# Two tables of 1,250 rows more looked up by one-hot products, and the gathers in groups of eight, four or two tables

### What does this kernel compute?

```python
e = jnp.stack([tbl_0[ids[:, 0]], tbl_1[ids[:, 1]], ..., tbl_25[ids[:, 25]]], axis=1)
combined = jnp.concatenate([e, r_dense_x[:, None, :]], axis=1)          # 512 x 27 x 128
interact = jnp.einsum('bfd,bgd->bfg', combined, combined)
z = interact[:, _TRIU_I, _TRIU_J]                                       # 512 x 351
h = jnp.concatenate([z, r_dense_x], axis=1)                             # 512 x 479
h = jnp.maximum(h @ W_top1 + b_top1, 0.0)                               # 479 x 512
h = jnp.maximum(h @ W_top2 + b_top2, 0.0)                               # 512 x 256
y = h @ W_top3                                                          # 256 x 1
```

### What does the change do?

The first two of the seven tables of 1,250 rows are looked up by one-hot products as well, in ten looks each, nine of whose one-hots are VectorE's. Fourteen tables are left to the gathers. They are gathered in groups: eight tables for 16 samples, four tables for 32 samples, or two tables for 64 samples are 128 rows. A round is 64 samples and takes 1 + 2 + 4 = 7 gathers, so 56 in all. A round is turned and emptied in two units, of three and of four gathers; eight units, which are two tiles, are turned between the lookups. The calls behind the lookups stand in a new order, written out, and there are five calls of `keep_busy` where there were seven. The last tile's last round is turned as four gathers of 16 samples. The layers are unchanged.

```diff
-HOT_ROWS = min(ROWS)
-HOT_TABLES = [f for f in range(TABLES) if ROWS[f] == HOT_ROWS]
+SMALL, NEXT = 1000, 1250
+HOT_TABLES = [f for f in range(TABLES) if ROWS[f] == SMALL] + [f for f in range(TABLES) if ROWS[f] == NEXT][:2]
 HOT = len(HOT_TABLES)
-LOOKS = 8
+LOOKS = [-(-ROWS[f] // P) for f in HOT_TABLES]
+MAX_LOOKS = max(LOOKS)
+DVE_LOOKS = [n - 1 for n in LOOKS]
+DVE_LOOKED = [sum(DVE_LOOKS[:j]) for j in range(HOT + 1)]
 COLD_TABLES = [f for f in range(TABLES) if f not in HOT_TABLES]
 COLD = len(COLD_TABLES)
 ORDER = COLD_TABLES + HOT_TABLES + [TABLES]
 DENSE_SLOT = TABLES
-SAMPLES = P // COLD
-GATHERS = BATCH // SAMPLES
-BLOCK = 4
-ROUNDS = GATHERS // BLOCK
+EIGHT, FOUR, TWO = slice(0, 8), slice(8, 12), slice(12, 14)
+ROUND_SAMPLES = 64
+ROUNDS = BATCH // ROUND_SAMPLES
 TILE_ROUNDS = ROUNDS // TILES
-ROUND = BLOCK * SAMPLES // GROUP
+EIGHTS, FOURS = ROUND_SAMPLES // 16, ROUND_SAMPLES // 32
+GATHERS = ROUNDS * (1 + FOURS + EIGHTS)
+ROUND_GATHERS = GATHERS // ROUNDS
+FIRST_FOUR, FIRST_EIGHT = ROUNDS, ROUNDS * (1 + FOURS)
+UNITS = 2 * ROUNDS
+ROUND = ROUND_SAMPLES // GROUP
 HALF_SUB = SUB // 2
 REACH = TABLES // 2
 WIDE = FEATS + REACH
@@ -36,12 +48,11 @@
 HID1, HID2 = 512, 256
 N1 = HID1 // P
 BUFS = 2
-DVE_LOOKS = 7
-HALF = LOOKS // 2
-TURN_AFTER = {2: 0, 3: 1, 4: 2, 6: 3, 7: 4, 8: 5, 9: 6}
+HALF = 4
+TURN_AFTER = {2: 0, 3: 1, 5: 2, 6: 3, 7: 4, 8: 5, 9: 6, 11: 7}
 EARLY = len(TURN_AFTER)
-W1_AFTER = 4
+W1_AFTER = 6
...
+            for r in range(ROUNDS):
+                k = ROUND_GATHERS * r
+                gather(k, r, rows_in[2 * r])
+                for n in range(FOURS):
+                    gather(k + 1 + n, FIRST_FOUR + FOURS * r + n, rows_in[2 * r])
+                for n in range(EIGHTS):
+                    gather(k + 1 + FOURS + n, FIRST_EIGHT + EIGHTS * r + n,
+                           rows_in[2 * r + 1] if r < ROUNDS - 1 else last_rows_in[n])
...
+            turn(0)
+            turn(1)
+            layer3(0)
+            layer3(1)
+            turn(2)
+            layer3(2)
...
-            def empty_block(r):
-                act.wait_ge(blocks_up, r + 1)
-                nc.scalar.copy(*block(r)).then_inc(act_blocks, 1)
+            def empty_unit(u):
+                act.wait_ge(units_up, u + 1)
+                bank = block_ps[u % 2]
+                if u % 2 == 0:
+                    nc.scalar.copy(samples_of(u, TWO), turned_rows(bank, 0, 1, TWO))
+                    last = nc.scalar.copy(samples_of(u, FOUR), turned_rows(bank, 1, FOURS, FOUR))
+                else:
+                    last = nc.scalar.copy(samples_of(u, EIGHT), turned_rows(bank, 0, EIGHTS, EIGHT))
+                last.then_inc(units_emptied, 1)
...
             pack(0)
             back(0)
-            empty_block(EARLY)
             layer1(0)
-            for t in range(1, LAST):
-                r = TILE_ROUNDS * (t + 1)
-                empty_block(r)
-                pack(t)
-                empty_block(r + 1)
-                back(t)
-                layer1(t)
-                empty_block(r + 2)
-                if t < LAST - 1:
-                    empty_block(r + 3)
-            for n in range(0, BLOCK, 2):
+            empty_unit(8)
+            empty_unit(9)
+            pack(1)
+            back(1)
+            empty_unit(10)
+            layer1(1)
+            empty_unit(11)
+            empty_unit(12)
+            empty_unit(13)
+            pack(2)
+            back(2)
+            layer1(2)
+            empty_unit(14)
...
-            def turn_block(r):
-                pe.wait_ge(rows_in[r], 16 * BLOCK)
-                if r >= 2:
-                    pe.wait_ge(act_blocks, r - 1)
-                for n in range(BLOCK):
-                    last = nc.tensor.transpose(block_ps[r % 2][:, P * n:P * (n + 1)], emb[:, BLOCK * r + n, :],
-                                               ident[:, :])
-                last.then_inc(blocks_up, 1)
+            def turn_unit(u):
+                gathers = EIGHTS if u % 2 else 1 + FOURS
+                first = ROUND_GATHERS * (u // 2) + (1 + FOURS if u % 2 else 0)
+                pe.wait_ge(rows_in[u], 16 * gathers)
+                if u >= 2:
+                    pe.wait_ge(units_emptied, u - 1)
+                for n in range(gathers):
+                    last = nc.tensor.transpose(block_ps[u % 2][:, P * n:P * (n + 1)], emb[:, first + n, :], ident[:, :])
+                last.then_inc(units_up, 1)
...
-            def gram_round(r):
-                t, q = divmod(r, TILE_ROUNDS)
-                pe.wait_ge(act_blocks, r + 1)
-                if q == 0 and t >= 2:
+            def gram_part(t, quarter):
+                u = 2 * (TILE_ROUNDS * t + quarter // 2) + 1
+                pe.wait_ge(units_emptied, u + 1)
+                if quarter == 0 and t >= 2:
                     pe.wait_ge(turned_ready, 2 * (t - 1))
-                products(t, range(ROUND * q, ROUND * (q + 1))).then_inc(grams_up, 1)
+                products(t, range(SUB // 4 * quarter, SUB // 4 * (quarter + 1))).then_inc(grams_up, 1)
...
             for j in range(HOT):
                 look_up(j)
                 if j in TURN_AFTER:
-                    turn_block(TURN_AFTER[j])
+                    turn_unit(TURN_AFTER[j])
             pe.wait_ge(look_emptied, HOT)
             pe.wait_ge(dense_placed, 1)
             pe.wait_ge(gram_blank, 1)
             pe.wait_ge(weights_in, 16 * (K1 + 1))
-            for r in range(EARLY):
-                gram_round(r)
+            for quarter in range(4):
+                gram_part(0, quarter)
                 keep_busy()
+            gram_part(1, 0)
+            keep_busy()
+            gram_part(1, 1)
             back(0)
             layer1(0)
-            turn_block(EARLY)
+            gram_part(1, 2)
+            gram_part(1, 3)
+            turn_unit(8)
+            turn_unit(9)
             layer2(0)
-            gram_round(EARLY)
-            for t in range(1, LAST):
-                r = TILE_ROUNDS * (t + 1)
-                turn_block(r)
-                gram_round(r)
-                turn_block(r + 1)
-                back(t)
-                gram_round(r + 1)
-                layer1(t)
-                turn_block(r + 2)
-                layer2(t)
-                gram_round(r + 2)
-                if t < LAST - 1:
-                    turn_block(r + 3)
-                    gram_round(r + 3)
+            gram_part(2, 0)
+            back(1)
+            gram_part(2, 1)
+            turn_unit(10)
+            layer1(1)
+            turn_unit(11)
+            layer2(1)
+            gram_part(2, 2)
+            turn_unit(12)
+            gram_part(2, 3)
+            turn_unit(13)
+            gram_part(3, 0)
+            back(2)
+            gram_part(3, 1)
+            layer1(2)
+            turn_unit(14)
+            layer2(2)
...
+            for n in range(EIGHTS):
                 pe.wait_ge(last_rows_in[n], 16)
-                nc.tensor.transpose(last_block_ps[n][:, 0:P], emb[:, GATHERS - BLOCK + n, :],
+                nc.tensor.transpose(last_block_ps[n][:, 0:P], emb[:, GATHERS - EIGHTS + n, :],
                                     ident[:, :]).then_inc(last_blocks_up, 1)
-            for n in range(BLOCK):
+            for n in range(EIGHTS):
                 if n % 2 == 0:
                     pe.wait_ge(act_last_blocks, n // 2 + 1)
                 else:
                     pe.wait_ge(dve_last_blocks, n // 2 + 1)
-                j = ROUND * (TILE_ROUNDS - 1) + (ROUND // BLOCK) * n
-                last = products(LAST, range(j, j + ROUND // BLOCK))
-            last.then_inc(grams_up, 1)
+                j = ROUND * (TILE_ROUNDS - 1) + LAST_ROUND * n
+                last = products(LAST, range(j, j + LAST_ROUND))
+            last.then_inc(grams_up, 2)
```

More of the change, by code:

```diff
@@ L61, in sem @@
             return ctx.enter_context(nc.semaphore(name))
-        row_of = sb("row_of", [P, LOOKS])
+        row_of = {n: sb(f"row_of_{n}", [P, n]) for n in sorted(set(LOOKS))}
         hot_ids_all = sb("hot_ids_all", [P, HOT, BATCH], i32)
[L66 to L72, removed]
+        table = [sb(f"table{v}", [P, MAX_LOOKS, DIM]) for v in range(BUFS)]
+        table_hi = [sb(f"table_hi{v}", [P, MAX_LOOKS, DIM], f32r) for v in range(BUFS)]
+        table_lo = [sb(f"table_lo{v}", [P, MAX_LOOKS, DIM], f32r) for v in range(BUFS)]
+        onehot = [sb(f"onehot{v}", [P, MAX_LOOKS, BATCH], f32r) for v in range(BUFS)]
+        ids_sb = sb("ids_sb", [P, GATHERS + 3], i32)
         rows_at = sb("rows_at", [P, GATHERS], i32)
@@ L91, in tower @@
         ident = sb("ident", [P, P])
-        block_ps = [ps(f"block_ps{k}", [P, BLOCK * P]) for k in range(2)]
+        block_ps = [ps(f"block_ps{k}", [P, BATCH]) for k in range(2)]
         gram_ps = [ps(f"gram_ps{k}", [P, 2, BATCH]) for k in range(2)]
-        back_ps = ps("back_ps", [P, BLOCK, P])
-        mlp_ps = ps("mlp_ps", [P, BLOCK, P])
+        back_ps = ps("back_ps", [P, N1, P])
+        mlp_ps = ps("mlp_ps", [P, N1, P])
```

(87 more changed lines are left out.)

41 lines of the change are left out of this document (20 added, 21 removed).

### What did one profiled run look like?

How to read it: one execution, slowest core, us unless ns; L and a number is a source line. 1 busy time by engine, 2 the same in 40 slices (tenths; PEclk the granted TensorE clock), 3 DMA queues, 4 the chain that set the end, 5 groups by cost and what they waited for, 6 DMA issues and landing times.

```text
span 110.4 us, 3335 instructions
## 1 busy us (share of the span) xinstructions
PE 95.5 (87%) x1458; PEld 75.0 (68%) x1458; DVE 52.5 (48%) x112; ACT 53.9 (49%) x86; POOL 68.4 (62%) x70
## 2 busy tenths in 40 slices
PE   4859989999699999997999779588997789996990
PEld 4747647887487887883646469457995669974970
DVE  3299979989999789920023000062003500047103
ACT  4075997899859789855002010516152262413330
POOL 2188778878778877777777777777677773000000
PEclk9999999999999999999999999999999999999999
DMA  2899786999999698222122211221212222000000
GB/s 56 245 331 331 266 255 205 231 305 317 229 315 336 235 295 262 59 55 52 49 53 76 53 49 48 53 70 53 49 48 67 58 53 53 0 0 6 0 0 1
DMA packets 6671, 14.40 MB, mean 130 GB/s; under 512 B 1921, under 2 KB 2177, under 8 KB 6657
## 3 DMA queue, kind: packets, MB, share of 16 engines
q1 hardware_dynamic: 4464, 9.74, 27.6%
q0 software_dynamic: 2048, 4.20, 14.6%
q10 hardware_dynamic: 144, 0.26, 1.0%
HBM read 14.19 MB, written 0.00 MB: 129 GB/s over the span
## 4 chain that ended last, share of the span: by engine, by line
PE 63%; POOL 13%; DMA 8%; ACT 5%; issue 5%; DVE 3%; DVEq 0%
POOL emb L203 13%; PE gram_ps L432 11%; PE gram_ps L398 9%; PE gram_ps L408 8%; PE back_ps L480 7%; PE block_ps L423 6%; DMA emb<-table_rows,rows_at 5%; PE mlp_ps L474 5%; PE back_ps L464 4%; PE mlp_ps L464 4%; DMA ids_sb<-ids 4%; ACT feats_t L311 3%; PE gram_ps L547 3%; PE mlp_ps L461 2%; PE mlp_ps L553 2%
## 5 line engine op out<-in xcount | busy, mean ns | idle before, releaser
L203 POOL DMA_INDIRECT emb<-table_rows,rows_at x64 | 67.8, 1060 | 23.0 <-issue 19.2
L224 DVE TENSOR_SCALAR onehot<-hot_ids_all,row_of 128x512 fp32r<-128x512 int32 x70 | 28.8, 480 | 0.1
L398 PE MATMUL gram_ps<-onehot,table_hi 128*128 128x512 f32 x80 | 22.8, 404 | 2.1 <-ACT table_hi L314 1.7
L408 PE MATMUL gram_ps<-onehot,table_lo 128*128 128x512 f32 x80 | 21.9, 395 | 0.2
L259 DVE TENSOR_TENSOR h<-mlp_ps,b_sb 128x256 f32<-128x256 f32 x4 | 1.7, 425 | 36.0 <-PE mlp_ps L474 31.1
L398 PEld LDWEIGHTS gram_ps<-onehot,table_hi 128*128 128x128 f32 x80 | 14.3, 188 | 6.1 <-ACT table_hi L314 1.9
L432 PEld LDWEIGHTS gram_ps<-feats_t 128*27 128x27 f32 x1024 | 10.8, 104 | 10.9 <-issue 5.5
L408 PEld LDWEIGHTS gram_ps<-onehot,table_lo 128*128 128x128 f32 x80 | 14.6, 188 | 4.6 <-DVE table_lo L232 1.7
L432 PE MATMUL gram_ps<-feats_t 128*27 128x27 f32 x1024 | 13.0, 192 | 3.3 <-ACT feats_t L311 2.4
L307 ACT COPY feats_t<-gram_ps 128x512 f32<-128x512 f32 x10 | 12.1, 1213 | 6.4 <-PE gram_ps L408 6.4
L311 ACT COPY feats_t<-block_ps 128x512 f32<-128x512 f32 x15 | 9.1, 603 | 11.6 <-PE block_ps L423 11.5
(11 more groups left out here) (59 smaller groups left out, 77.9 us busy)
## 6 DMA issues: line engine op xcount, KB each, us to landing
table<-tbl SPq DMA_DIRECT2D x9, 512.0 KB, 4.4
hot_ids_all<-hot_ids SPq DMA_DIRECT2D x9, 256.0 KB, 5.4
emb<-table_rows,rows_at POOLq DMA_INDIRECT x64, 4.0
w_sb<-w SPq DMA_DIRECT2D x4, 256.0 KB, 5.3
table<-tbl SPq DMA_DIRECT2D x2, 256.0 KB, 4.9
w_sb<-w SPq DMA_DIRECT2D x1, 512.0 KB, 4.9
hot_ids_all<-hot_ids ACTq DMA_DIRECT2D x1, 256.0 KB, 4.2
dense_sb<-dense SPq DMA_DIRECT2D x1, 256.0 KB, 6.9
```

Source lines behind the costliest of these rows:

```text
L203: nc.gpsimd.indirect_dma_start(emb[:, k, :], None, table_rows, bass.IndirectOffsetOnAxis(ap=rows_at[:, k:k + 1], axis=0),).then_inc(rows_i ...
L224: nc.vector.tensor_scalar(onehot[v][:, c, :], hot_ids_all[:, j, :], row_of[:, c:c + 1], None, ALU.is_equal).then_inc(dve_onehots, 1)
L398: nc.tensor.matmul(look_ps[v], table_hi[v][:, c, :], onehot[v][:, c, :], start=(c == 0), stop=False)
L408: last = nc.tensor.matmul(look_ps[v], table_lo[v][:, c, :], onehot[v][:, c, :], start=False, stop=(c == LOOKS - 1))
```

### What were the times without the change?

| what | before |
|---|---|
| time, median of 3 runs | 114.4 us (113.83 to 114.46) |
| time of the profiled execution | 112.29 us |
| its span | 110.4 us |
| TensorE busy | 95.5 us (87%) |
| VectorE busy | 52.5 us (48%) |
| ScalarE busy | 53.9 us (49%) |
| GpSimd busy | 68.4 us (62%), of it 64 gathers of 1,060 ns |
| one-hots on VectorE, 70 | 28.8 us |
| low parts on VectorE, 9 | 11.0 us, 1,223 ns of one |
| HBM read | 14.19 MB |
| granted TensorE clock | 1.0 of full speed |

### Faster or slower?

Run time went up by 1.9%.

The changed kernel takes 115.8 us (114.83 to 116.73) where the kernel before takes 114.12 us, measured again beside it: a ratio of 1.019, 95% interval 1.011 to 1.027, or 2.1 us slower by the ratio (1.7 us by the medians). Timed once more on another chip, the same kernel gave 115.63 us against 113.23 us, 1.020 (1.001 to 1.038). The ratios leave out each kernel's slowest executions, such as five of 13 of the kernel before, in another set, that took 117.9 to 119.8 us.

What follows compares the result with a forecast made beforehand. TensorE was taken to set the pace, with gathers off the path. Terms 9.2 + 0.3 - 2.1 - 0.9 - 1.8 - 0.9 = +3.8 us, less about half a microsecond, gave 117.6 us, between 115.3 and 119.6 us.

Steps and rivals of the forecast that it cites:

- The two lookups, 9.2 us of products and 0.3 us of waiting for VectorE: In the lookups, two tables more add 40 matmuls on TensorE, 9.2 us, plus 0.3 us because VectorE needs longer per table.
- VectorE's lead of 2 us: In the lookups, VectorE ran ahead of TensorE by about 2 us, so its 5.2 us per table adds only 0.3 us.
- The wait for gathered rows in the lookups, 0.9 us, goes: TensorE's one 0.9 us wait for a gather in the lookups goes, since a unit falls due with fewer gathers behind it.
- The fillers, 2.1 us: Behind the lookups, five filler products stand where seven stood, taking 2.1 us off TensorE's path.
- Transposes 0.9 us: Eight transposes fewer on TensorE at 0.11 us each take off 0.9 us.
- waits for emptied blocks 1.8 us: Of four waits of products for ScalarE's emptying of a block, 2.4 us, about one is left, 1.8 us less.
- other waits 0.5 us: Shorter waits elsewhere in the tail, between layers, may give back about half a microsecond through interleaving with more independent work.
- Eight gathers fewer lie off the path, some 11 us of GpSimd: GpSimd stops issuing gathers at about 92 us, before TensorE's last transposes at 98.8 us, so cutting eight gathers saves no time.

### Why was the prediction right in its direction and its range, and where its steps missed?

The main cause of the outcome is that looking up two tables of 1,250 rows more (the wide tables) costs more than the rest of the change gives back, both large: with the two lookups taken out of the changed kernel it took 106.17 us, beside 115.63 us with them and 113.23 us for the kernel before, on one chip. So the two lookups cost 9.5 us, and the rest of the change wins 6 to 7 us. The forecast was 117.6 us, 3.2 us above before; 115.8 us was measured, 2.1 us slower by the ratio. Its terms add up to 117.7 us. Both sides of the sum were sized too small, the cost by about 1 us and the gain by about 2 us, and these errors partly cancel: the difference was missed by 1.1 us, the gain alone by over 2 us. That much of the nearness is luck. Below, the tail is the time from the first product of pairs to the end, and slow first looks are the first products of the lookups where they took 0.43 us each in place of 0.23 us.

- *The two lookups, 9.2 us of products and 0.3 us of waiting for VectorE.* They took 10.4 and 10.45 us in two traces, 5.5 us the first wide table and 4.9 to 5.0 us the second. The price of the products was right: in the changed kernel with eight gathers more, where TensorE had been held up and VectorE was further ahead, 32 of the 40 took 0.23 us each. The step that missed is VectorE's lead of 2 us. In the kernel before VectorE wrote its last one-hot 1.7 us ahead of the end of the lookups, at 47.56 us, but it handed over its last low part only 0.2 us before TensorE began on it, as these lines of the kernel before show (45.13 and 1.22 us end at 46.35 us):

```profile
45.13 1.22 DVE L232 TENSOR_TENSOR table_lo<-table,table_hi 128x1024 fp32r<-128x1024 f32 x1
```

```profile
46.52 1.09 PE L408 MATMUL gram_ps<-onehot,table_lo 128*128 128x512 f32 x4
```

In the changed kernel the low part of the first wide table ended at 52.5 us and held TensorE up, and VectorE needs 5.0 us from one wide low part to the next (51.03 to 56.00) where TensorE has 4.6 us of products. With 4.6 us of their products left out the stretch became only 2.4 us shorter.
- *The wait for gathered rows in the lookups, 0.9 us, goes.* This is not shown. In both traces of the changed kernel it is gone, but both began with slow first looks, which bring TensorE to the rows 1.3 to 2.5 us later. Two variants of the changed kernel began without them and did wait at the same place, for the rows turned behind the ninth table, 2.55 us with the low products of the wide tables left out and 0.23 us with both lookups left out, and nothing ahead of that wait was altered in the first.
- *The fillers, 2.1 us.* Right: the kernel before with five of seven took 111.41 against 114.22 us, with 2.1 us off its tail.
- *Transposes 0.9 us, waits for emptied blocks 1.8 us, other waits 0.5 us.* Together with the fillers these made 5.3 us; the tail became shorter by 7.7 and 7.4 us. The waits for emptied blocks went from 2.4 to 0.7 us, as forecast. What was mis-sized is the other waits: the second layer's wait for ScalarE, 1.2 us, and a gap of 0.8 us ahead of a filler are gone. The kernel before with only the new order of calls (its five fillers among it) has a tail of 55.5 us instead of 59.7 us. The last 3.5 us come with the new layout: 1.6 us because two whole tiles are turned among the lookups, so that no block (the rows of four gathers) has to be turned and emptied between the products and the first layer (1.1 us there instead of 2.7 us), 0.45 us for four transposes more, 0.65 us for a gap, and 0.8 us that are not told apart.
- *Eight gathers fewer lie off the path, some 11 us of GpSimd.* As a reading this failed, though it cost the sum nothing, since the gathers were in fact cut. It was read from the end of the kernel, where GpSimd is done before TensorE asks, and there it holds: the tail was 52.2 us with eight gathers put back and 52.0 us without. But the gathers are also due between the lookups, three or four at a time. With eight put back the kernel took 121.66 us, 5.9 us more by the medians and 4.7 us by the ratios, with 5.8 us of waits for rows in the lookups. Nor did the cut free 11 us of GpSimd: its 56 gathers took 67.1 us, the 64 before 67.8 us.

What stays open: how much of each timed execution is slow first looks. Four of eight traces had them, both of the changed kernel's among these, and one of them was of a kernel before but for its fillers; two other variants of the changed kernel had none. If the changed kernel had them more often, up to 2.5 us of its time would come from there, and the 2.1 us could be read otherwise. Two things speak against that and do not prove it. The first product later by 9.7 us and the tail shorter by 7.4 to 7.7 us, which leave them out, agree with the measured 2.1 us. And the fastest executions differ as the typical ones do: 114.83 us after against 112.54 us before on one chip, 114.19 against 111.81 us on the other.

### What carries over to other kernels?

A queue that is done early at the end of a kernel may still be late in its middle: ask at every place where its data fall due, not at the last. Read a helper's lead where it hands over each piece, not where it stops: here VectorE stopped 1.7 us ahead, and its low part came 0.2 us before it was needed. When work is added, count each engine per unit added, here 5.0 us of VectorE beside 4.6 us of TensorE. A change that bundles a cost with a reordering can be worse than its parts: here the layout and order without the two lookups measured 0.945 of the time before, and fewer fillers alone 0.978.

### What did the runs show of the hardware?

**Matmuls at half speed that the clock row doesn't always show.** A product of 512 columns takes 0.43 us in the slow first looks and 0.23 us later, as at TensorE's two levels of 1.2 and 2.4 GHz. The granted clock of such stretches: the first looks of the kernel with eight gathers more, the same kernel at 56 us, and the first looks of the kernel after (columns: stretch, length, busy time and instructions of each engine, granted clock, DMA share, GB/s):

```profile
9.00:12.00 3.00, 3.00 (x10) 2.33 (x9) 3.00 (x7) 0.72 (x1) 2.39 (x3) 0.63 0.93 280
```

```profile
56.00:58.00 2.00, 2.00 (x7) 1.71 (x8) 0.97 (x3) 1.19 (x3) 1.48 (x2) 0.50 0.13 33
```

```profile
9.00:12.00 3.00, 3.00 (x8) 2.31 (x7) 3.00 (x7) 1.05 (x1) 2.39 (x3) 1.00 0.93 305
```

The first two rows say 0.63 and 0.50, the third 1.00 for the same slow products: the length of the instruction is the surer sign. The second row has a DMA share of 0.13, so full DMA engines are not what slows them. There, in the kernel with eight gathers more, the products had fallen to 0.43 us behind a wait of 2.29 us for rows; behind waits of 2.55 and 2.82 us in two other traces they stayed at 0.23 us. The Trainium skill, "TensorE: Matmul & The Clock Gate", Part 1, gives 426.7 ns from start to start at 512 columns for the cold array and 215.7 ns for the warm one, says that the number of cold matmuls at the start varies from run to run of one kernel, and warns that the clock's trace events can be unreliable. The traces agree, with 0.43 us and, a little above the page's figure, 0.23 us, with none to some 14 slow products at the start, and with the 1.00 beside them.

**Gathers that take longer beside VectorE's one-hots.** GpSimd's timeline of the kernel after, at the end of the lookups, and VectorE's in the same stretch:

```profile
56.81 2.78 POOL L218 DMA_INDIRECT emb<-table_rows,rows_at  x1 [0.30 <-issue]
59.89 0.94 POOL L218 DMA_INDIRECT emb<-table_rows,rows_at  x1 [0.30 <-issue]
```

```profile
56.00 1.48 DVE L258 TENSOR_TENSOR table_lo<-table,table_hi 128x1280 fp32r<-128x1280 f32 x1
57.41 2.06 DVE L249 TENSOR_SCALAR onehot<-hot_ids_all,row_of 128x512 fp32r<-128x512 int32 x5
```

The gather that spans VectorE's last five one-hots takes 2.78 us, and each one after VectorE falls idle takes 0.94 us, while the DMA share of 57 to 60 us is 0.09, so the table loads are not what held it. Over the whole kernel after, the 26 gathers that overlap one-hots by more than 0.1 us took 1.49 us in the mean, and the 30 others 0.94 us, also the five of them that lie beside nothing but a low part. In the kernel before it was 21 gathers of 1.30 us and 43 of 0.94 us. That is 14 us of lengthening after and 7 us before, which nearly makes up for eight gathers fewer, and so 56 gathers beside longer lookups took GpSimd as long as 64 before. The Trainium skill, "SBUF — State Buffer", section "Who interferes with whom", has VectorE and GpSimd share a pair of ports that one instruction in VectorE's two-port modes holds whole, and names `tensor_scalar` among the VectorE operations that can enter them where their operands allow it; the trace agrees with that, and no run here separated it from other causes.
